# Routing in six slots, the first block table between groups, attention ahead of the expert part in three slots

## What was changed

Six things are changed.

1. The routing takes six slots instead of five: `placed`, `at`, and the last `open` and `opened` go from lag 3 to lag 4, the weights from lag 4 to lag 5. The last group has the same lags as the others. The row stores begin a slot later (`STORE_LAG`).
2. Table 0's steps 0 to 2 are in slots 44 to 46 and its steps 3 to 5 in slots 53 to 55. (Before: slots 47 to 52, where group 4 is routed from slot 47 to 51.) Table 1 stays.
3. In slots 62, 63 and 64 TensorE, VectorE, ScalarE and SP do the slot's attention work first and `ffn` after it; before, this was so in slot 62 alone.
4. SP's first three block loads go one each to slots 58, 59 and 60; before, two in slot 60 and one in slot 61.
5. In `plan_gathers` the extra half beat after each odd tile's first gather is kept for tiles 0 to 11 alone. From tile 12 one tile is gathered and summed per beat instead of two in three, as far as the y blocks allow: tile 25's sum goes from beat 68 to 64, tile 31's from beat 76 to 75.
6. The second piece of the constant tables (225.5 KB) is transferred ahead of wo, wg and bo.

```diff
--- before.py
+++ after.py
@@ -76,7 +76,7 @@
 AREA = N + SPARE
 OPENED = 2 ** 15 + 2 ** 13
 LAST_LAG = [0, 1, 2, 3, 4, 5]
-STORE_LAG = [4, 4]
+STORE_LAG = [5, 5]
 YB = 6
 YS = 6
 FLIGHT = 4
@@ -84,8 +84,8 @@
 FULL_AT = 16
 STARTS = [0, CHOICES * FULL_AT - E, NJ]
 JW = max(STARTS[1], STARTS[2] - STARTS[1])
-TABLE = [47, 75]
-TABLE_LAG = [[0, 1, 2, 3, 4, 5], [0, 1, 2, 3, 4, 5]]
+TABLE = [44, 75]
+TABLE_LAG = [[0, 1, 2, 9, 10, 11], [0, 1, 2, 3, 4, 5]]
 FFN = UNITS - 2
 XBUF = 5
 XG = 4
@@ -416,7 +416,7 @@
             for t in range(NT):
                 free = sum_slot[t - YB] + 1 if t >= YB else 0
                 for k in range(CHOICES):
-                    last = at_half[t, k] = max(last + 1 + (k and t % 2), 2 * (sum_after(t) + 2), 2 * free)
+                    last = at_half[t, k] = max(last + 1 + (k and t % 2 and t < 12), 2 * (sum_after(t) + 2), 2 * free)
                 sum_slot[t] = max(last // 2 + 2, sum_slot.get(t - 1, 0) + 1)
             return at_half, {j: t for t, j in sum_slot.items()}

@@ -480,16 +480,17 @@
         route_steps = [["best0", "equal0", "lowest0", "key0", "pick0"],
                        ["masked", "best1", "equal1", "lowest1", "part"],
                        ["key1", "pick1", "both"],
-                       (),
+                       (), (),
                        ["sum", "tiny", "one", "inverse", "weight0", "weight1"]]

         def route_names(r, lag):

-            if lag != 3:
-                return route_steps[lag]
-            if GROUPS[r][0] >= FULL_AT:
-                return [None, None, "place", "mid", "open0", "opened0", "count", "placed", "at", "open1", "opened1"]
-            return [None, None, "place", "count", "placed", "at", "open0"] + ["opened0"] * (r > 0)
+            halves = GROUPS[r][0] >= FULL_AT
+            if lag == 3:
+                return [None, None, "place"] + ["mid", "open0", "opened0"] * halves + ["count"]
+            if lag == 4:
+                return ["placed", "at"] + (["open1", "opened1"] if halves else ["open0"] + ["opened0"] * (r > 0))
+            return route_steps[lag]

         def route_plan(s):

@@ -539,10 +540,10 @@
                 sp.dma_start(bq_sb[:, c:c + 1], bq[c * P:(c + 1) * P].unsqueeze(1)).then_inc(d_bq, 16)
             load_x(1)
             sp.dma_start(heads_sb[:, :], consts[:, at["heads"][0]:at["heads"][1]]).then_inc(d_heads, 16)
+            sp.dma_start(cst[:, FIRST:at["heads"][0]], consts[:, FIRST:at["heads"][0]]).then_inc(d_tables, 16)
             sp.dma_start(wo_sb[:, :, :], wo.rearrange("(c p) n -> p c n", p=P)).then_inc(d_wo, 16)
             sp.dma_start(wg_sb[:, :, :], wg.rearrange("(c p) n -> p c n", p=P)).then_inc(d_wo, 16)
             sp.dma_start(bo_sb[:, :], bo.partition_broadcast(P)).then_inc(d_bo, 16)
-            sp.dma_start(cst[:, FIRST:at["heads"][0]], consts[:, FIRST:at["heads"][0]]).then_inc(d_tables, 16)
             for g in range(2, XBUF):
                 load_x(g)

@@ -604,7 +605,7 @@
                     sp.dma_start(y_dram[bass.ds(block_row[i], P), :], y_sb[i % YS][:, :].bitcast(I32)).then_inc(d_y[i % FLIGHT], 16)

             for s in SLOTS:
-                if s > FFN:
+                if s > FFN + 2:
                     ffn(ffn_at(s))
                 if s == 44:
                     load_w2(0)
@@ -633,10 +634,9 @@
                     for e, row in enumerate(addresses(tail_at, 0, E, E * AREA - SPARE)):
                         sp.dma_start(xe_dram[bass.ds(row, SPARE), :].rearrange("(p j) d -> p (j d)", p=P),
                                      consts[:, at["zero"][0]:at["zero"][1]]).then_inc(d_zero, 16)
-                if FFN - 2 <= s <= FFN:
-                    for i in range(2 * (s - FFN + 2), min(XG - 1, 2 * (s - FFN + 3))):
-                        load_x_block(i)
-                if s == FFN:
+                if s in range(FFN - 4, FFN - 4 + XG - 1):
+                    load_x_block(s - FFN + 4)
+                if FFN <= s <= FFN + 2:
                     ffn(ffn_at(s))
             def load_x1(t):
                 if t >= YB:
```

## The program it belongs to

```python
x = x + tanh(g_xattn) * cross_attention(layernorm(x), ctx, ctx)   # 16 heads of 16
t = layernorm(x)
logits = t @ Wg                                   # 8 experts
probs = softmax(logits); top_w, top_i = top_k(probs, 2)
top_w = top_w / (sum(top_w) + 1e-8)
h = square(relu(t @ W1[e]))                       # 256 -> 512, per expert
y = h @ W2[e]                                     # 512 -> 256
x = x + tanh(g_ffn) * sum over the 2 chosen e of top_w * y
```

## The kernel as it stood

| | us |
|---|---|
| median of 3 runs | 563.62 (561.76 to 563.80) |
| profiled execution | 561.1 |
| its span, first to last instruction | 559.3 |
| TensorE busy | 519.6 |
| VectorE busy | 371.8 |
| ScalarE busy | 280.5 |
| GpSimd busy | 245.2 |
| mean granted TensorE clock | 0.978 |

### One profiled run, no edit

One profiled execution on the slowest core, in us unless ns is written; L12 is line 12 of the kernel. 1 busy time (PEld: TensorE's weight loads), 2 busy tenths in 40 slices (PEclk: granted clock), 3 DMA queues, 4 the chain that ended last, 5 costly groups with the idle time before them and its releaser, 6 DMA issues.

```text
span 559.3 us, 13369 instructions
## 1 busy us (share of the span) xinstructions
PE 519.6 (93%) x4133; PEld 473.9 (85%) x4133; DVE 371.8 (66%) x949; ACT 280.5 (50%) x564; POOL 245.2 (44%) x346
## 2 busy tenths in 40 slices
PE   4599999999999999799989999999999999999990
PEld 3499999988999999798878888999999999999980
DVE  5655567678686768878557688544445766667662
ACT  3345455654555454364544555555555555555540
POOL 5165434766668744555342532000004445444453
PEclk9999999999999999799999999999999999999995
DMA  7202212424323253154542646432224666676654
GB/s 231 84 0 62 93 56 87 142 96 132 124 96 115 86 189 105 39 171 152 169 124 84 192 156 219 146 104 77 76 76 146 183 202 197 191 210 190 184 175 131
DMA packets 63874, 73.93 MB, mean 132 GB/s; under 512 B 8128, under 2 KB 56512, under 8 KB 63808
## 3 DMA queue, kind: packets, MB, share of 16 engines
q1 hardware_dynamic: 56560, 55.45, 31.2%
q0 software_dynamic: 6272, 16.79, 10.2%
q10 hardware_dynamic: 976, 0.84, 0.5%
HBM read 42.78 MB, written 32.37 MB: 134 GB/s over the span
## 4 chain that ended last, share of the span: by engine, by line
PE 83%; DVE 8%; issue 4%; ACT 2%; POOL 1%; DMA 0%; SPq 0%; POOLq 0%; DVEq 0%; ACTq 0%
PE pair L947 41%; PE pair L1151 11%; PE pair L1033 9%; PE pair L984 5%; PE pair L1168 3%; PE pair L996 3%; PE pair L1153 2%; PE pair L1211 2%; PE pair L1045 1%; PE pair L1054 1%; PE pair L1064 1%; PE pair L1106 1%; PE pair L1220 1%; DVE top L1394 1%; DVE open L1299 1%
## 5 line engine op out<-in xcount | busy, mean ns | idle before, releaser
L718 POOL DMA_INDIRECT ys<-y_scratch,list_at x64 | 64.7, 1011 | 143.2 <-ACT hThi L808 92.3
L703 POOL DMA_INDIRECT xe_scratch<-stage,list_at x64 | 66.6, 1040 | 49.8 <-ACT hrelu L824 11.2
L947 PE MATMUL pair<-w2hi,hThi 128*128 x284 | 80.0, 282 | 1.9 <-issue 0.9
L947 PE MATMUL pair<-w2lo,hThi 128*128 x284 | 80.2, 282 | 0.0
L1337 DVE TENSOR_TENSOR hTlo<-pair,hThi 128x512 fp32r<-128x512 f32 x71 | 49.0, 691 | 46.6 <-ACT hThi L808 38.8
L947 PE MATMUL pair<-w2hi,hTlo 128*128 x284 | 79.4, 280 | 0.0
L1151 PE MATMUL pair<-long,probT 128*128 128x136 f32 x512 | 73.0, 285 | 0.7 <-ACT probT L887 0.6
L1353 DVE TENSOR_TENSOR hsq<-pair,hrelu 128x512 f32<-128x512 f32 x71 | 49.1, 691 | 35.4 <-ACT hrelu L824 31.4
L824 ACT ACTIVATE hrelu<-pair 128x512 f32<-128x512 f32 x71 | 42.6, 600 | 51.7 <-PE pair L947 47.1
L1151 PEld LDWEIGHTS pair<-long,probT 128*128 128x128 f32 x512 | 63.9, 190 | 4.4 <-ACT probT L887 3.6
L947 PE MATMUL pair<-w1hi,xgThi 128*128 x142 | 62.2, 438 | 0.4 <-issue 0.4
(11 more groups left out here) (184 smaller groups left out, 1280.0 us busy)
## 6 DMA issues: line engine op xcount, KB each, us to landing
xg<-xe_scratch SPq DMA_DIRECT2D x71, 128.0 KB
y_scratch<-y_sb SPq DMA_DIRECT2D x71, 128.0 KB
raw<-in_L_ffn_W SPq DMA_DIRECT2D x16, 512.0 KB
xs<-in_x SPq DMA_DIRECT2D x16, 256.0 KB, 3.7
x_scratch<-xs SPq DMA_DIRECT2D x16, 256.0 KB, 2.1
xn_scratch<-xn SPq DMA_DIRECT2D x16, 256.0 KB
stage<-xn_scratch SPq DMA_DIRECT2D x32, 128.0 KB
x1s<-x_scratch SPq DMA_DIRECT2D x32, 128.0 KB
```

What stands on the lines that cost most here:

```text
L703: pool.indirect_dma_start(xe_dram[:, :], bass.IndirectOffsetOnAxis(ap=list_at[:, k, t:t + 1], axis=0), stage[i][:, :], None).then_inc(d_xe ...
L718: pool.indirect_dma_start(ys[t % YB][:, k, :].bitcast(I32), None, y_dram[:, :], bass.IndirectOffsetOnAxis(ap=list_at[:, k, t:t + 1], axis= ...
L947: mm = pe.matmul(dst, l(k), r(k), start=(k == 0 and i == 0), stop=(k == n - 1 and i == 2))
```

## A guess before measuring

Bound taken: TensorE's work, its pauses and its lower clock level. Gains of 2.8 + 0.4 + 1.1 + 2.3 + 0.2 = 6.8 us off the 563.62 us median gave 556.8 us, range 553.5 to 561.5.

## On the chip

Faster: a run takes 0.91% less time than it did.

The changed kernel takes **557.59 us** (median of 5 runs, 555.39 to 558.11); the kernel before, run beside it, 561.85 us (561.28 to 563.8). The medians differ by 4.3 us; the ratio over all these runs is 0.9909, interval 0.9879 to 0.9938: 0.9% faster. Measured a second time, beside 564.39 us of the kernel before, it gave 557.49 us and 0.9877 (0.9851 to 0.9903), 6.9 us by the medians. The forecast was 556.8 us, in a range of 553.5 to 561.5. The profiled execution took 558.11 us, its span fell from 559.3 to 556.2 us.

The account below looks back on a forecast made before the run.

Parts of the forecast that it names:

- Slot 50: Moving the first table away cuts TensorE's loss in slot 50 from 5.55 to 2.7 us, a gain of 2.8 us.
- The stretch behind: Sign: in slot 50, output projection to the end of the row maximum product takes 4.3 us or less.
- the clock's part: Time lost to TensorE's lower clock after slot 50's pause: 1.08 us, as in slot 58; before the change 2.28 us.
- Rival (a): GpSimd's bias addition still holds `open0` in slot 50, pause near 3 us; only 4.0 us gained, 559.6 us; chance 0.19.
- I take nothing: The first table's early steps in slots 44 to 46 cost nothing; 0.5 us if the lighter slots' cover is short.
- The last table step: Block 0's rows known in slot 55 instead of 52, first wanted in slot 58; no cost counted.
- Six-slot routing: 0.4 us from the logits copy in slot 26, 1.1 us (-0.5 to 2) from evener VectorE work in the expert part.
- Row stores a slot later: nothing: GpSimd's last scatter ends in slot 77, the first load needing it is issued in slot 83; no effect.
- Attention first: Attention ahead of expert work in slots 62 to 64 removes TensorE waits of 1.02, 0.40 and 0.82 us; gain 2.3 us.
- Gathers: One tile per slot from tile 12: tail keeps its length, last y store perhaps sooner; 0.2 us (0 to 1).
- Rival (c): DMA engines become the bound in blocks 50 to 62, slots growing to 4.45 us; 569.7 us; chance 0.07.
- Rival (b): With shorter pauses in slots 50 and 58 TensorE's clock doesn't fall, 2 x 1.1 us more gained; 554.6 us; chance 0.10.

## Review

### Why the prediction was right, and where it was not

The time came out 0.8 us above the forecast, but as the difference of larger numbers than the sum held, and with some luck. The gain of 6.8 us was taken off 563.62 us, the median of three runs; over the five runs of the result the kernel before had 561.85 us, from which the same sum gives 555.1 us, 2.5 us under the measured time. Measured gains are 4.3 and 6.9 us.

- **Slot 50: right.** 2.8 us forecast, 2.7 measured and 2.7 when undone; `open0` 0.52 us (under 0.9), the wait 1.44 us (under 1.8), `count` in all 4.7 us (4.9 forecast). The stretch behind took 4.64 us, not 4.3: the clock's part was taken from slot 58's pause, and was 1.4 in place of 1.08 us. Rival (a), the hold staying, is refuted. One thing in the reading of the hold doesn't fit: `open0` starts 0.41 us ahead of L771 in the rows before (226.26 and 226.67), while GpSimd still issues a row store, and was held all the same; `ahead` likewise, 0.28 us ahead. What held them until L771 began isn't shown.
- **"I take nothing" for slots 44 to 46: wrong**, by 0.7 us: 0.5 because step 1 stands ahead of `attnTlo` in slot 45 and the routing's weights now in slot 44, 0.2 by the hold of `ahead`. The upper bound of 0.5 us was nearly it.
- **The last table step: the step that failed.** It was costed by VectorE's load and by when its rows are wanted. Its PSUM bank was overlooked: the wait of the next-but-one user of the shared banks, 1.25 us, and slot 56 longer by 1.9 us. It could have been told beforehand: the order of the shared banks' users is in the code.
- **Six-slot routing: the size short, the price missed.** 1.5 us forecast with the logits copy, 2.3 measured in those slots. "Row stores a slot later: nothing" was wrong: the exponentials of slots 38 and 62 came late beside them.
- **Attention first: right in kind.** All three pauses went; 3.1 us by the run that undid it, 1.8 net, 2.3 forecast.
- **Gathers: the tail isn't bound by the last gather alone.** 0.2 us forecast, 2.1 measured in the trace. Rival (c), the DMA engines as bound, is refuted, by the stretch from 495 to 515 us, after:

```profile
495.00:515.00 20.00, 20.00 (x142) 18.57 (x142) 14.94 (x30) 10.62 (x23) 11.06 (x11) 1.00 0.78 230
```

  They moved 230 GB/s at 0.78 (193 at 0.64 in the same stretch before), and the slots stayed at 3.46 us.
- **The clock.** Rival (b) didn't come, and the reverse did at two places: a second fall before slot 1, and one at 300 us behind the same 0.80 us pause that brought none before. Together 3 us that no step of the sum held. The second fall before slot 1 failed to come in six kernels that hold the change; whether it is the change or chance stays open (below).

### What to carry to other kernels

When a step is moved, list what it holds as well as what it costs: a PSUM bank whose next-but-one user may now come at once, and the steps that stand behind it in its queue. In a slot where TensorE waits for one small VectorE result, put that result ahead of every longer step that it doesn't need; here one such line gave as much as rearranging whole slots. And look at what GpSimd issues at the moment a product ends on which another engine waits.

### What the hardware did that was not expected

**A release by TensorE can come late while GpSimd issues an indirect DMA.** Over the 14 traces there are 448 exponentials (L884). In 371 the product that they need ended outside any DMA_INDIRECT, and not one started over 0.3 us behind it. In 77 it ended within one: 36 started 0.32 to 1.42 us behind the product, the other 41 at most 0.25 us. ScalarE was free in all but one of the 371. So the issue is needed but not enough. The 14 that were latest (0.71 us and more) have one thing in common: two row stores stand on end right ahead of the bias addition L771, which is so in none of the other 63. Whether L771 has a part in it wasn't tried. In the run with the table back VectorE was late together with ScalarE, each waiting for a TensorE product (both at 259.8 us, the products ended at 258.4 and 258.5), so it isn't one engine's start. The ends of TensorE's products are modelled, though, and the mechanism wasn't isolated: that the issue causes it is argued from this count and from the run with the stores moved.

**The same pause doesn't always lower TensorE's clock.** Each fall lasted 3.4 us (at times 6.8) at 1.2 GHz. Behind the 1.45 us pause of slot 50 it fell in 7 of the 9 traces that have it, behind the 1.35 us pause of slot 58 in 7 of 11, behind the 0.80 us pause of slot 66 in 9 of 11 (not in the kernel before). Before slot 1 it fell twice in 7 of the 13 traces of kernels with the change in them, and in the other 6, some with no edit ahead of slot 50, only once or for 6.8 us on end, which is 1.1 to 1.9 us less by slot 2. With the pauses at 0.43 us or less the clock stayed up in two of three traces; in the third it fell at 259.0 us, behind one of 0.43 us. So single profiles of this kernel differ by 1 to 4 us through the clock alone, and one must look at each fall before an edit is given a difference.
